# A routed layer's hidden units moved from the free dimension to the partitions, and the query/key biases moved from VectorE to ScalarE

**Trace summary.** One profiled execution on the slowest core, in us unless ns is written; L12 is line 12 of the kernel. 1 busy time (PEld: TensorE's weight loads), 2 busy tenths in 40 slices (PEclk: granted clock), 3 DMA queues, 4 the chain that ended last, 5 costly groups with the idle time before them and its releaser, 6 DMA issues.

```text
span 765.4 us, 14071 instructions
## 1 busy us (share of the span) xinstructions
PE 597.7 (78%) x4513; PEld 428.1 (56%) x4513; DVE 478.1 (62%) x1231; ACT 327.6 (43%) x671; POOL 283.5 (37%) x373
## 2 busy tenths in 40 slices
PE   4629999997557988788528998972579999868897
PEld 3516666765444665465415666651446666646776
DVE  5867888875867777657572333326677777664222
ACT  1204444443323655455305555533135565554342
POOL 1323656654214323234205776743233333250000
PEclk9558999999679999999757999995699999998999
DMA  7961111111423575711101111114333233006452
GB/s 235 353 209 27 43 39 42 42 43 29 110 71 96 135 170 141 216 44 29 30 0 39 53 49 46 49 36 113 90 90 75 66 82 93 21 2 173 123 142 60
DMA packets 65413, 67.06 MB, mean 88 GB/s; under 512 B 9208, under 2 KB 55392, under 8 KB 63392
## 3 DMA queue, kind: packets, MB, share of 16 engines
q1 hardware_dynamic: 55616, 53.71, 25.1%
q0 software_dynamic: 4992, 10.23, 5.0%
q10 hardware_dynamic: 4736, 2.23, 1.1%
HBM read 51.02 MB, written 14.60 MB: 86 GB/s over the span
## 4 chain that ended last, share of the span: by engine, by line
PE 56%; DVE 17%; DMA 7%; ACT 6%; issue 5%; POOL 4%; SPq 4%; ACTq 1%; DVEq 0%; POOLq 0%
PE bank L1402 14%; PE bank L1422 8%; DVE arena L1119 5%; PE bank L1411 4%; PE bank L1693 4%; PE bank L1704 4%; PE bank L1490 3%; ACT arena L695 3%; PE bank L1508 3%; PE bank L1519 3%; DMA qp<-mT 2%; POOL arena L550 2%; PE bank L1537 2%; PE bank L1493 2%; DVE hn L869 1%
## 5 line engine op out<-in xcount | busy, mean ns | idle before, releaser
L1119 DVE TENSOR_REDUCE arena<-bank 128x2 f32<-128x512 f32 (+1 forms) x192 | 127.4, 687 | 45.5 <-PE bank L1493 45.3
L550 POOL TENSOR_SCALAR_AFFINE_SELECT arena<-arena 128x512 f32<-128x512 f32 x128 | 78.3, 635 | 167.3 <-ACT arena L695 167.3
L695 ACT ACTIVATE arena<-bank 128x512 f32<-128x512 f32 x192 | 100.8, 607 | 60.4 <-PE bank L1508 52.1
L1490 PE MATMUL bank<-kp,qp 128*128 128x256 bf16 (+1 forms) x512 | 75.0, 251 | 6.6 <-DVE hn L1098 3.3
L1402 PE MATMUL bank<-arena,kp 128*128 x156 | 77.2, 619 | 1.8 <-issue 1.1
L1508 PE MATMUL bank<-qp,kp 128*128 128x256 bf16 (+1 forms) x512 | 58.9, 253 | 14.3 <-DMA qp<-mT 8.7
L1009 DVE TENSOR_TENSOR arena<-bank,side 128x512 f32<-128x512 f32 x39 | 27.0, 692 | 64.2 <-PE bank L1402 64.2
L1493 PE MATMUL bank<-mask_q,ident_bf 128*128 128x256 bf16 (+1 forms) x192 | 60.5, 315 | 0.0
L1508 PEld LDWEIGHTS bank<-qp,kp 128*128 128x128 bf16 x512 | 41.3, 100 | 32.6 <-ACT arena L695 15.8
L506 POOL DMA_INDIRECT y_dram<-kp,sidx x39 | 38.4, 985 | 49.9 <-DVE kp L1024 49.9
L1490 PEld LDWEIGHTS bank<-kp,qp 128*128 128x128 bf16 x512 | 37.2, 99 | 29.1 <-DVE arena L1119 12.8
(11 more groups left out here) (215 smaller groups left out, 1212.4 us busy)
## 6 DMA issues: line engine op xcount, KB each, us to landing
wide<-in_e_w SPq DMA_DIRECT2D x48, 256.0 KB, 3.0
qk_dram<-arena SPq DMA_DIRECT2D x48, 128.0 KB, 1.8
wide<-b_dram SPq DMA_DIRECT2D x1, 4096.0 KB, 12.8
qp<-qk_dram SPq DMA_DIRECT2D x16, 192.0 KB
kp<-qk_dram SPq DMA_DIRECT2D x16, 192.0 KB
arena<-in_W1a SPq DMA_DIRECT2D x8, 256.0 KB, 7.1
arena<-in_W1b SPq DMA_DIRECT2D x8, 256.0 KB, 6.8
arena<-in_W SPq DMA_DIRECT2D x8, 256.0 KB, 7.4
```

What stands on the lines that cost most here:

```text
L550: pool.affine_select(out=v, in_=v, compare_op=ALU.is_ge, fill=0.0, base=0, pattern=[[0, HG], [1, P]], channel_multiplier=-1).then_inc(s.cu ...
L695: act.activation(prob[:, gr % 2, t * BLK:(t + 1) * BLK], bank[4 + t][:], ACT.Exp, scale=ATT_SCALE).then_inc(s.exp, 1)
L1119: dve.tensor_reduce(mmax[:, int(u >= 4), h:h + n], bank[2 + u % 2][:].rearrange("p (h k) -> p h k", h=n), AX.X, ALU.max).then_inc(s.red, 1)
L1490: pe.matmul(dst[:, j * keys:(j + 1) * keys], qp[:, r, h + t * P:h + (t + 1) * P], kp[:, r, h:h + keys], start=(j == 0), stop=False, skip_g ...
```

**Starting point.**

| what | value |
|---|---|
| time, median of 3 | 765.15 us (763.56 to 766.1) |
| profiled execution: its own time | 767.42 us |
| its span in the profile, granted clock | 765.4 us, 0.9 |
| busy in the span | PE 597.7 (78%), PEld 428.1, DVE 478.1 (62%), ACT 327.6 (43%), POOL 283.5 (37%) |
| 16 DMA engines: queue 1 | 53.71 MB, 25.1% of the span |
| 95 to 290 us | PE busy 162.49 of 195 us, DVE 150.96 |
| 440 to 480 us | PE busy 36.82 of 40 us, POOL 28.08 |
| 610 to 700 us | PE busy 76.85 of 90 us, DVE 61.34, ACT 51.57, POOL 31.51 |

**Reference program.**

```python
# layer A: gated token mixture (called m = 0 in the kernel)
a = xf @ W1a_e + b1a_e
b = xf @ W1b_e + b1b_e
y = jax.nn.silu(a) * b @ W2_e + b2_e          # acc + w_e * y, w_e is 0 but for the top 2 experts
# two layers: attention, then a mixture
x = x + _attn(_ln(x), ...)                    # q = h @ wq + bq, k = h @ wk + bk, causal softmax
x = x + _token_moe(_ln(x), ...)               # layer 0 (m = 1): gelu(h @ w1 + b1) @ w2 + b2, top 2 per token
x = x + _seq_moe(_ln(x), ...)                 # layer 1: experts chosen once per sequence
```

**Patch.** In both routed layers the first product takes the weights in four 128x128 pieces as the stationary operand and the tokens as the moving one, so that hidden units lie on the partitions. ScalarE adds the bias of a in the activation, four times 128x128 (Silu or Gelu), straight from PSUM; for m = 0 VectorE adds the bias of b and multiplies in four fused instructions. The four transposes and their copy, the additions of broadcast bias rows and the rows themselves are gone. The first products' weights are no longer resident: for each tile SyncE loads its expert's (two of 256 KB for m = 0, one for m = 1) into a ring of three, and the second products' weights of m = 1 are loaded ahead of attention of layer 0, not within it. In attention, ScalarE adds the biases of queries and keys and VectorE makes the first and second bf16 parts, which were ScalarE's; the order within a step changes on TensorE, ScalarE and VectorE.

```diff
-        wa0, wb0, w20 = views([([E, F], F32), ([E, F], F32), ([E, FC, D], F32)])
-        b1row0, = views([([2, E, F], F32)], wide)
-        wa1, w21 = views([([E, F], F32), ([E, FC, D], F32)], wide)
-        b1row1, = views([([E, F], F32)], side)
-
-        tile_bufs = [([XG, D], F32), ([2, P], F32), ([2, F], F32), ([2, F], F32), ([2, F], F32), ([2, FC, P], F32),
-                     ([YT, D], F32)]
+        w20, w1ring0 = views([([E, FC, D], F32), ([WS, 2, F], F32)])
+        w21, w1ring1 = views([([E, FC, D], F32), ([WS, 1, F], F32)], wide)
+
+        tile_bufs = [([XG, D], F32), ([2, P], F32), ([2, FC, P], F32), ([2, FC, P], F32), ([YT, D], F32)]
...
             def expert_weights(m, e):
-                done = w_ld[e // 2]
-                if m == 0:
-                    sp.dma_start(wa0[:, e, :], W1a[e]).then_inc(done, 16)
-                    sp.dma_start(wb0[:, e, :], W1b[e]).then_inc(done, 16)
-                    sp.dma_start(w20[:, e], W2[e].rearrange("(c p) d -> p c d", p=P)).then_inc(done, 16)
-                else:
-                    sp.dma_start(wa1[:, e, :], e_w1[0][e]).then_inc(done, 16)
-                    sp.dma_start(w21[:, e], e_w2[0][e].rearrange("(c p) d -> p c d", p=P)).then_inc(done, 16)
+                w2, src = ((w20, W2), (w21, e_w2[0]))[m]
+                sp.dma_start(w2[:, e], src[e].rearrange("(c p) d -> p c d", p=P)).then_inc(w_ld[e // 2], 16)
+
+            def tile_weights(m):
+                ring, sources = ((w1ring0, (W1a, W1b)), (w1ring1, (e_w1[0],)))[m]
+                sp.wait_ge(prep[m].eid, m + 1)
+                for n in range(NTILE):
+                    e = sp.value_load(eid[0:1, n:n + 1], min_val=0, max_val=E - 1)
+                    if n >= WS:
+                        sp.wait_ge(moe[m].a_mm if m else moe[m].b_mm, m * NTILE + n - WS + 1)
+                    for i, src in enumerate(sources):
+                        sp.dma_start(ring[:, n % WS, i, :], src[bass.ds(e, 1)].rearrange("a p f -> (a p) f")
+                                     ).then_inc(w1_ld[n % WS], 16)
...
-                        for e in ((0, 1), (2, 3), (4, 5), (6, 7), (), ())[b]:
-                            expert_weights(1, e)
-                        if b == 4:
-                            bias_rows(1)
...
             store_rows(0)
+            tile_weights(0)
+            for e in range(E):
+                expert_weights(1, e)
             combine_loads(0)
...
                 def nonlinear(n):
-                    act.wait_ge(x.ab, m * NTILE + n + 1)
-                    if m == 0:
-                        act.activation(a32[:, n % 2, :], a32[:, n % 2, :], ACT.Silu).then_inc(x.act, 1)
-                    else:
-                        if n >= 2:
-                            act.wait_ge(x.t_mm, m * NTILE + n - 1)
-                        act.activation(u[:, n % 2, :], a32[:, n % 2, :], ACT.Gelu).then_inc(x.u, 1)
-
-                def u_out(n):
-                    act.wait_ge(x.t_mm, m * NTILE + n + 1)
+                    e = act.value_load(eid[0:1, n:n + 1], min_val=0, max_val=E - 1)
+                    bias = experts_col("e_b1" if m else "b1a")
+                    act.wait_ge(x.a_mm, m * NTILE + n + 1)
                     if n >= 2:
                         act.wait_ge(x.y_mm, m * NTILE + n - 1)
-                    act.activation(uT[:, n % 2].rearrange("p c t -> p (c t)"), bank[4 + n % 2][:], ACT.Copy
-                                   ).then_inc(x.uT, 1)
-
+                    for c in range(FC):
+                        chunk = bank[n % 2][:, c * P:(c + 1) * P]
+                        if m == 0:
+                            act.activation(a32[:, n % 2, c, :], chunk, ACT.Silu, bias=bias[:, bass.ds(e, 1), c]
+                                           ).then_inc(x.act, 1)
+                        else:
+                            act.activation(u[:, n % 2, c, :], chunk, ACT.Gelu, bias=bias[:, bass.ds(e, 1), c]
+                                           ).then_inc(x.u, 1)
+
+                act.wait_ge(prep[m].eid, m + 1)
                 x_out(0)
                 x_out(1)
                 nonlinear(0)
-                for n in range(NTILE + 1):
-                    if n >= 1:
-                        u_out(n - 1)
-                    if n + 2 < NTILE:
-                        x_out(n + 2)
+                for n in range(1, NTILE):
                     if n + 1 < NTILE:
-                        nonlinear(n + 1)
+                        x_out(n + 1)
+                    nonlinear(n)
...
-                def part(a, r, n):
-                    if n == 0:
-                        act.wait_ge(s.qk, l * PER["qk"] + a + 1)
-                        if l or a >= 2:
-                            for done in stored:
-                                act.wait_ge(done, l * PER["qk_st"] + 16 * (a - 1))
-                        act.activation(qks[:, r, 0], qk32, ACT.Copy).then_inc(s.p1, 1)
-                    else:
-                        act.wait_ge(s.r, l * PER["r"] + a + 1)
-                        act.activation(qks[:, r, 1], qkr, ACT.Copy).then_inc(s.p2, 1)
+                def project(a):
+                    act.wait_ge(s.qk_mm, l * PER["qk_mm"] + a + 1)
+                    if l or a:
+                        act.wait_ge(s.r, l * PER["r"] + a)
+                    act.activation(qk32[:, 0, :], bank[0][:, 0:S], ACT.Identity, bias=col("bq", l))
+                    act.activation(qk32[:, 1, :], bank[0][:, S:2 * S], ACT.Identity, bias=col("bk", l)
+                                   ).then_inc(s.qk, 1)
...
                 def step(b, k, more_a, more_b):
                     if more_a:
-                        part(b + 2, (k + 2) % RING, 0)
-                    if b:
-                        attended(b - 1, 1)
-                    if more_a:
-                        part(b + 2, (k + 2) % RING, 1)
+                        project(b + 2)
                     exps(b, 0)
                     exps(b, 1)
                     exps(b, 2)
                     normal_T(b + 1)
                     attended(b, 0)
-                    exps(b, 3, [0])
+                    exps(b, 3)
                     maxima_T(b + 1)
-                    exps(b, 3, [1, 2])
+                    attended(b, 1)
...
+                def gate(n, e):
+                    bias = experts_col("b1b")
+                    dve.wait_ge(x.b_mm, n + 1)
                     if n >= 2:
-                        dve.wait_ge(x.t_mm, m * NTILE + n - 1)
-                    dve.tensor_tensor(u[:, n % 2, :], a32[:, n % 2, :], b32[:, n % 2, :], ALU.mult).then_inc(x.u, 1)
-
-                def y_out(n):
+                        dve.wait_ge(x.y_mm, n - 1)
+                    for c in range(FC):
+                        dve.wait_ge(x.act, FC * n + c + 1)
+                        dve.scalar_tensor_tensor(out=u[:, n % 2, c, :], in0=bank[2 + n % 2][:, c * P:(c + 1) * P],
+                                                 scalar=bias[:, bass.ds(e, 1), c], in1=a32[:, n % 2, c, :],
+                                                 op0=ALU.add, op1=ALU.mult).then_inc(x.u, 1)
...
-                def project(a):
-                    dve.wait_ge(s.qk_mm, l * PER["qk_mm"] + a + 1)
-                    dve.tensor_scalar(qk32[:, 0, :], bank[0][:, 0:S], col("bq", l), None, ALU.add)
-                    dve.tensor_scalar(qk32[:, 1, :], bank[0][:, S:2 * S], col("bk", l), None, ALU.add
-                                      ).then_inc(s.qk, 1)
-
                 def rest(a, r):
+                    dve.wait_ge(s.qk, l * PER["qk"] + a + 1)
+                    if l or a >= 2:
+                        for done in stored:
+                            dve.wait_ge(done, l * PER["qk_st"] + 16 * (a - 1))
+                    dve.tensor_copy(qks[:, r, 0], qk32).then_inc(s.p1, 1)
                     dve.wait_ge(s.p1, l * PER["p1"] + a + 1)
                     dve.tensor_tensor(qkr, qk32, qks[:, r, 0], ALU.subtract).then_inc(s.r, 1)
 
                 def rest2(a, r):
+                    dve.wait_ge(s.r, l * PER["r"] + a + 1)
+                    dve.tensor_copy(qks[:, r, 1], qkr).then_inc(s.p2, 1)
                     dve.wait_ge(s.p2, l * PER["p2"] + a + 1)
                     dve.tensor_tensor(qks[:, r, 2], qkr, qks[:, r, 1], ALU.subtract).then_inc(s.p3, 1)
...
                     normalize(b + 1)
                     if more_b:
-                        for u in range(6, SUNITS):
+                        for u in range(6, 10):
                             reduce(b + 1, u)
+                    residual(b + 1)
+                    if more_b:
+                        reduce(b + 1, 10)
+                        reduce(b + 1, 11)
                         minus_max(b + 1)
...
                 def first(n):
-                    expert[n] = pe.value_load(eid[0:1, n:n + 1], min_val=0, max_val=E - 1)
+                    pe.wait_ge(w1_ld[n % WS], 2 * m * W1_LD[n % WS] + 16 * (2 - m) * (n // WS + 1))
+                    pe.wait_ge(x.xT, m * NTILE + n + 1)
```

(121 more changed lines are left out.)

58 lines of the change are left out of this document (10 added, 48 removed).

**Outcome.** Run time went down by 3.6%.

The changed kernel takes 739.86 us (median of 4, 736.1 to 741.75) against 765.62 us before (median of 4): the ratio is 0.9639, with a 95% interval of 0.9599 to 0.968. That is 25.8 us less, not the 58 us of the forecast. The time lies above the range by 2 us.

A forecast was written before the change was run, and what follows sets the result against it. TensorE bounds the first routed layer, GpSimd's gather and scatter become the second's floor, and attention's step has a serial end. Savings of 17, 17, 18, 5 and 1 us sum to 58 us, forecast 707 us, range 685 to 738 us.

The forecast's parts named there:

- First routed layer: First routed layer's tiles, TensorE full: four transposes removed, 0.44 us off each 3.15 us tile, 39 tiles, 17 us.
- Second routed layer: Second routed layer's 39 tiles: from 2.8 us each to a GpSimd gather and scatter floor of about 2.3 us, counted 17 us.
- Attention's order: Attention steps of 15.2 us: last exponentials and cut beside last maxima, 1.3 us off each of about 14 steps, 18 us.
- Transfers taken out of layer 0's attention: Layer 0's attention: with weight and bias-row loads gone, some 5 us of waits for transfers go.
- The strongest rival, the weight ring: First routed layer: 512 KB a tile lands late, 3.9 us a tile, 29 us longer; at worst about 775 us; slower 0.08.
- the start: Start of the kernel: 1 us goes with the weight and bias-row loads.

**Why the prediction was right in its direction and 33 us too optimistic.**

The main cause lies in attention, from which the forecast expected 23 us less (18 from the new order of a step, 5 from loads taken out of layer 0's). Over both layers it took 237.2 us before and 240.5 after in the profiled execution; two other runs with the same attention took 234.4 and 236.0, and with attention's order and engines put back it took 230.8. So the loads gave 6.4 us, a little more than forecast, and the new order cost time instead of saving 18 us. It does a group of TensorE's attend products earlier, and TensorE then reaches score products whose PSUM bank is not yet free: the reductions that free it stand in VectorE's queue behind the work that splits queries and keys into bf16 parts (the part work). The biases moved to ScalarE and the casts moved to VectorE made that wait longer still. With that work placed later and the engines put back, the kernel took 720.8 us instead of 739.9.

**First routed layer: right in mechanism, and the sum partly by luck.** The forecast took 0.44 us for four transposes off a tile of 3.15 us, 17 us in all. The tile became 2.79 us, and the 39 tiles with their stalls went from 131.2 to 112.7 us, 18.5 us less. Of these, 39 times 0.36 us is 14.0; the other 4.5 us come from a shorter start and fewer stalls between the tiles, which the forecast had not counted. TensorE was the limit before (busy 128.4 of 131.2 us) and is after (111.4 of 112.7). Cutting a 512-column fp32 product into four pieces with four weight loads cost 0.07 us a tile. The Trainium skill, in "FP8 and Floating Point Precision", section "TensorE Precision Notes", says that true FP32 takes four passes through the array. The trace agrees: two 128 x 512 products, 1024 columns, took 1.72 us, that is 4 x 1024 columns at 2.4 GHz (an estimate, 1.71 us), at a granted clock of 0.98.

**Second routed layer: right mechanism, floor mis-sized.** The forecast named GpSimd's gather and scatter as the floor, at about 2.3 us a tile, and counted 17 us. The tiles went from 109.7 to 101.3 us, 8.4 us less. The floor was 2.57 us: gather 0.97, scatter 0.99, and 0.30 us before each of the two, where the forecast had in effect counted the gap once. With the gathers left out the tile took 2.15 us and the kernel 724.3 us, which shows that GpSimd holds the pace and that TensorE stands 0.4 us behind it. (By its own figures, from 2.8 to 2.3 us on 39 tiles, the forecast should have counted 20 us and not 17.)

**Attention's order: the step that failed.** The forecast was 1.3 us off each of about 14 steps, because TensorE's own work would leave about 2 us. The step with query and key work went from 15.20 to 15.89 us instead, and only that without went down, from 14.70 to 13.89. The room was misread too: about 2 us is the average over a longer stretch with other work in it (busy 76.85 of 90 us), while in the full step before the change TensorE was busy 14.25 of 15.20 us, which leaves 0.95. Of the diff I had weighed what moved on TensorE and left out what VectorE does meanwhile. The part work stood between the reductions before the change too, but TensorE had attend products to do in that time and waited for no reduction. In the new order it idled 1.15 and 0.81 us in each such step for reductions queued behind the part work. The move of the biases and casts was priced by its length (two casts for two biases) and not by its place, behind ScalarE's copy of the attended tile. The Trainium skill says in "PSUM — Partial Sum Buffer", section "Engine vs sequencer instructions", that the queues of ScalarE, VectorE and GpSimd are strict FIFO. The trace agrees: the second reduction started at 570.02 us, behind the cast and the subtraction, though its scores had been ready since about 568.5.

Four runs, all with the new order on TensorE, take the engines and the place of the part work apart. The column heads say after which reductions the first and the second part's work stand:

| | 1st and 2nd | later |
|---|---|---|
| biases on ScalarE, casts on VectorE | 739.9 us, step 15.89 | 737.2 us, step 15.1 to 16.6 |
| biases on VectorE, casts on ScalarE | 732.4 us, step 15.38 | 720.8 us, step 14.2 to 14.7 |

"Later" is the 2nd and 4th in the upper row, the 2nd and 3rd in the lower, so the two columns do not differ by quite the same step. The lower left entry is the new order alone, with VectorE's part work at its places of before the change: 15.38 us is already more than 15.20. Neither move alone recovers the order's worth. Later work on the new engines took TensorE's wait for reductions from 1.96 to 0.32 us, but a wait of 0.9 to 1.3 us appeared at the next sequence's first scores, where queries and keys come back through DRAM. That this wait is for their transfer is read from the times and not shown. With the old engines the parts are early enough for both. With attention wholly as before and the new routed layers the kernel took 732.9 us, so the change's attention part, as written, costs 7 us by the medians (4 to 5 by attention's own stretches in two runs), and the best of these arrangements is worth 12 us of the 18 that were forecast.

**Transfers taken out of layer 0's attention: right, and hidden by the loss.** The forecast said 5 us. With the loads gone and attention's order and engines as before, layer 0's attention took 115.0 us against 122.1, 7.1 us less, and layer 1's 115.7 against 115.1. In the changed kernel the longer steps ate a part of it: layer 0 shows -3.4 us. Layer 1 shows +6.8 us, but two of its steps (16.86 and 17.50 us) ran at a granted clock of 0.90 in that execution; in two other runs with the same attention it shows +2.3 and +2.1.

**What was not foreseen.** The time from TensorE's last product in the first layer to the combine was 12.3 us in the profiled execution and 9.6 before. The loads that left attention now stand ahead of the combine's, and look like the cause, but they are not shown to be: in five other runs with the same order the wait for the combine's loads was 5.54 to 5.70 us, as with these loads behind them (5.77), and not 7.76.

**The strongest rival, the weight ring, did not come.** The fear was that the 512 KB that each tile of the first layer now loads would land too late, after 10 us, and a tile would take 3.9 us. With 231 GB/s moving and the DMA engines 73% busy, TensorE was still busy 111.4 of 112.7 us. (The 775 us put on this rival is also too low by its own terms: 29 us longer, less the 6 us for the loads and the start, with nothing from the second layer and from attention's order, is 788 us.)

**What to carry to other kernels.**

When work moves between engines, price its place in the receiving queue first: ask what it waits for, and which release for the busiest engine then stands behind it. Ask the same when only the busiest engine's order changes: work that it did earlier no longer covers the wait. Take the room for a gain from the step itself, not from an average over a longer stretch. And before a single execution's wait gets a cause, look for it in the other runs. A busy total that hardly changes (VectorE 11.3 to 11.6 us a step here) hides two microseconds of idle time on TensorE. When a wait is taken away, look for the deadline just behind it, here the round trip of queries and keys through memory, before promising the gain.

**What the runs showed that I had not expected.**

GpSimd spends 0.30 us before every indirect transfer even when nothing holds it, so a gather and a scatter cost 2.57 us of its queue and not 1.96.

VectorE's part work and GpSimd's work stretch each other. In the changed kernel the first cast, with GpSimd idle beside it, took 0.43 us. The second, beside GpSimd's causal cut and copy, took 0.84 us, and the copy of two 128x128 tiles took 1.21 us, where it took 0.52 us before the change (GpSimd's timeline after, then before):

```profile
571.14 1.21 POOL L534 COPY arena<-hn 128x128 f32<-128x128 f32 x2
```

```profile
600.71 0.52 POOL L532 COPY arena<-hn 128x128 f32<-128x128 f32 x2
```

It is not the casts alone. With the casts back on ScalarE and the new order kept, the copy meets VectorE's second subtraction, which takes 0.79 us where it took 0.69 before the change:

```profile
577.27 0.79 DVE L1093 TENSOR_TENSOR arena<-arena 128x512 bf16<-128x512 f32 x1 [0.86 <-ACT arena L686]
577.47 0.98 POOL L534 COPY arena<-hn 128x128 f32<-128x128 f32 x2
```

The Trainium skill, in "SBUF — State Buffer", section "SBUF: two separate sides", says that GpSimd and VectorE, when VectorE is in a two-port mode or has both inputs in SBUF beside a GpSimd operation that reads SBUF, take one shared port pair in turn, each for a whole instruction. These durations agree with it, but no run here separates that cause from others.
